# Splitting waits by tile of 128 rows, and moving them to the products of the half they stand for

### What does this kernel compute?

```python
# x (32, 256, 256), adj (32, 256, 256), nodemask (32, 256)
def L0(x, adj, W):                      # cat[x, adj @ x / deg] @ W.T, relu
    agg = einsum('bij,bjf->bif', adj, x) / maximum(adj.sum(-1), EPS)
    return relu(concat([x, agg], 2) @ W.T)
def L1(x, adj, W1, b1, g, be, W2, b2):  # two hypergraph convolutions, H = (adj != 0)
    h = layer_norm(relu(hconv(x, adj, W1, b1)), g, be)   # 512 hidden features
    return hconv(h, adj, W2, b2) + x
def L2(X, adj, mask, Wqk, Wv):
    q, k = split(X @ Wqk, 2); v = X @ Wv
    agg = einsum('bij,bjd->bid', adj, k * mask)
    w = scale * mask * einsum('bid,bid->bi', q, agg)
    return softmax(w, axis=1)[:, :, None] * v
def L3(X, A, Wv, bv, aw, ab, Wk, bk):   # attention-weighted transition T, three hops
    T = row_normalise(A * exp(leaky_relu(sj + si + ab)))
    return relu(X @ Wk[0] + bk[0] + T @ X @ Wk[1] + bk[1] + T @ T @ X @ Wk[2] + bk[2])
for L in (L0, L1, L2, L3):
    x = layernorm(x + L(x))
```

### What was edited?

The three terms of a product are now taken term by term over all k, not k by k, and the wait for the low part (`low_ready`) stands ahead of the last term of the first half. Semaphores that were raised once per batch, after both tiles of 128 rows (`s_x1`, `s_x2`, `s_x3`, `s_xo`, `s_qv`, `s_y2h`, `s_y2l`, `s_y01`), are raised once per tile, and some consumers wait for the tile that they need. The order of the stages and the number of products stay.

```diff
-            def product(out, lhs, rhs, k_tiles):
-                for k in range(k_tiles):
-                    (lh, ll), (rh, rl) = lhs(k), rhs(k)
-                    mm(out, lh, rh, k == 0, False)
-                    mm(out, lh, rl, False, False)
-                    last = mm(out, ll, rh, False, k == k_tiles - 1)
+            def product(out, lhs, rhs, k_tiles, rhs_last=False, low_ready=None):
+                last_terms = [(1, 0), (0, 1)] if rhs_last else [(0, 1), (1, 0)]
+                for n, (l, r) in enumerate([(0, 0)] + last_terms):
+                    if n == 2 and low_ready:
+                        low_ready()
+                    for k in range(k_tiles):
+                        last = mm(out, lhs(k)[l], rhs(k)[r], n == 0 and k == 0, n == 2 and k == k_tiles - 1)
                 return last
+            def at_first(m, wait):
+                return wait if m == 0 else None
...
             def l2_qv(b):                      # TensorE
                 first(b, c_w2)
-                ready(pe, s_x2tl, b)
                 ready(pe, s_x2th, b)
                 reuse(pe, s_x3tl, b)
                 for m, ps in enumerate((B2, A2)):
                     last = product(ps[:, :], lambda k: (x2th[:, k, cut(m)], x2tl[:, k, cut(m)]),
-                                   lambda k: (w2h[:, k, :], w2l[:, k, :]), KF)
+                                   lambda k: (w2h[:, k, :], w2l[:, k, :]), KF,
+                                   low_ready=at_first(m, lambda: ready(pe, s_x2tl, b)))
                     last.then_inc(s_qvmm, 1)
             def l2_agg(b):                     # TensorE
                 s = b.slot(RING)
-                ready(pe, s_x2ml, b)
                 ready(pe, s_x2mh, b)
-                ready(pe, s_qv, b)
+                pe.wait_ge(s_qv, b.count(KN, 1))
                 for m in range(KN):
                     last = product(tiles(B2)[:, m, :], lambda k: (ath[:, s, k, cut(m)], atl[:, s, k, cut(m)]),
-                                   lambda k: (x2mh[:, k, :], x2ml[:, k, :]), KN)
+                                   lambda k: (x2mh[:, k, :], x2ml[:, k, :]), KN, True,
+                                   at_first(m, lambda: ready(pe, s_x2ml, b)))
...
             def l2_qv(b):                      # ScalarE
                 for m, ps in enumerate((B2, A2)):
                     act.wait_ge(s_qvmm, b.count(KN, m + 1))
-                    last = copy(qv[:, m, :], ps[:, :])
-                last.then_inc(s_qv, 1)
+                    copy(qv[:, m, :], ps[:, :]).then_inc(s_qv, 1)
```

More of the change, by code:

```diff
@@ L368, in store @@
             def store(b):
-                ready(sp, s_xo, b)
+                sp.wait_ge(s_xo, b.count(KN, KN))
                 sp.dma_start(out_d[b.number(), :, :, :], xo[:, b.slot(2), :, :]).then_inc(stored[b.slot(2)], 16)
@@ L401, in spread, with transposes @@
                 return nc.tensor.transpose(out, column.to_broadcast([P, P]), ident[:, :])
-            def transposes(ps, src):
+            def transposes(ps, src, s_src, b):
                 for m in range(KN):
+                    pe.wait_ge(s_src, b.count(KN, m + 1))
                     for k in range(KF):
@@ L455, in l0_y @@
                 reuse(pe, s_r0, b)
-                ready(pe, s_x0tl, b)
                 ready(pe, s_x0th, b)
@@ L460, in l0_y @@
                     last = product(ps[:, :], lambda k: (x0th[:, k, cut(m)], x0tl[:, k, cut(m)]),
-                                   lambda k: (w0h[:, k, :], w0l[:, k, :]), KF)
+                                   lambda k: (w0h[:, k, :], w0l[:, k, :]), KF,
+                                   low_ready=at_first(m, lambda: ready(pe, s_x0tl, b)))
                     last.then_inc(s_y0mm, 1)
@@ L501, in l1_sx @@
                 ready(pe, s_ss, b)
-                ready(pe, s_x1, b)
+                pe.wait_ge(s_x1, b.count(KN, KN))
                 reuse(pe, s_u, b)
@@ L513, in l1_r @@
                 first(b, c_c2)
-                ready(pe, s_sxl, b)
                 ready(pe, s_sxh, b)
@@ L519, in l1_r @@
                                    lambda k: (w1h[:, k, cut(m)], w1l[:, k, cut(m)]),
-                                   lambda k: (sxh[:, k, :], sxl[:, k, :]), KF)
+                                   lambda k: (sxh[:, k, :], sxl[:, k, :]), KF, True,
+                                   at_first(m, lambda: ready(pe, s_sxl, b)))
                     if m % 2:
@@ L526, in l1_v @@
                 first(b, c_g)
+                pe.wait_ge(s_r1h2, b.count(2, 2))
                 ready(pe, s_r1l2, b)
-                ready(pe, s_r1l, b)
                 for m, ps in enumerate((A1, B1)):
                     product(ps[:, 0:NO], lambda k: (r1h[:, k, cut(m)], r1l[:, k, cut(m)]),
-                            lambda k: (gh[:, k, :], gl[:, k, :]), KH)
+                            lambda k: (gh[:, k, :], gl[:, k, :]), KH,
+                            low_ready=at_first(m, lambda: ready(pe, s_r1l, b)))
                 ready(pe, s_sq1, b)
@@ L547, in l2_tr @@
                 first(b, c_m2)
-                ready(pe, s_x2, b)
                 reuse(pe, s_esum, b)
-                transposes(A2, x2[:, b.slot(2), :, :]).then_inc(s_x2tr, 1)
+                transposes(A2, x2[:, b.slot(2), :, :], s_x2, b).then_inc(s_x2tr, 1)
             def l2_qv(b):
                 first(b, c_w2)
-                ready(pe, s_x2tl, b)
                 ready(pe, s_x2th, b)
@@ L582, in l3_tr @@
             def l3_tr(b):
-                ready(pe, s_x3, b)
-                transposes(B2, x3[:, b.slot(2), :, :]).then_inc(s_x3tr, 1)
+                transposes(B2, x3[:, b.slot(2), :, :], s_x3, b).then_inc(s_x3tr, 1)
             def l3_y2(b):
                 first(b, c_w3)
-                ready(pe, s_x3tl, b)
                 ready(pe, s_x3th, b)
@@ L593, in l3_y2 @@
                     last = product(ps[:, 0:NO], lambda k: (x3th[:, k, cut(m)], x3tl[:, k, cut(m)]),
-                                   lambda k: (w3h[:, k, 2 * F:3 * F + 2], w3l[:, k, 2 * F:3 * F + 2]), KF)
+                                   lambda k: (w3h[:, k, 2 * F:3 * F + 2], w3l[:, k, 2 * F:3 * F + 2]), KF,
+                                   low_ready=at_first(m, lambda: ready(pe, s_x3tl, b)))
                     last.then_inc(s_y2mm, 1)
@@ L598, in l3_si_rows @@
                 ready(pe, s_sji, b)
-                ready(pe, s_y2l, b)
+                pe.wait_ge(s_y2l, b.count(KN, 1))
                 for m in range(KN):
@@ L604, in l3_y01 @@
             def l3_y01(b):
-                ready(pe, s_y2l, b)
-                ready(pe, s_ez, b)
+                pe.wait_ge(s_y2l, b.count(KN, KN))
+                ready(pe, s_sji, b)
                 for m, ps in enumerate((A3, B3)):
+                    if m == 1:
+                        ready(pe, s_ez, b)
                     last = product(ps[:, :], lambda k: (x3th[:, k, cut(m)], x3tl[:, k, cut(m)]),
@@ L613, in l3_p2 @@
             def l3_p2(b):
-                ready(pe, s_all, b)
                 ready(pe, s_alh, b)
-                ready(pe, s_y2h, b)
-                ready(pe, s_y01, b)
+                pe.wait_ge(s_y2l, b.count(KN, KN))
                 for m, ps in enumerate((A3, B3)):
+                    pe.wait_ge(s_y01, b.count(KN, m + 1))
                     last = product(ps[:, 0:NO], lambda k: (alh[:, k, cut(m)], all_[:, k, cut(m)]),
-                                   lambda k: (y2h[:, k, :], y2l[:, k, :]), KN)
+                                   lambda k: (y2h[:, k, :], y2l[:, k, :]), KN,
+                                   low_ready=at_first(m, lambda: ready(pe, s_all, b)))
                 last.then_inc(s_p2mm, 1)
             def l3_p1(b):
-                ready(pe, s_z3l, b)
                 ready(pe, s_z3h, b)
@@ L629, in l3_p1 @@
                     last = product(tiles(A3)[:, m, :], lambda k: (alh[:, k, cut(m)], all_[:, k, cut(m)]),
-                                   lambda k: (z3h[:, k, :], z3l[:, k, :]), KN)
+                                   lambda k: (z3h[:, k, :], z3l[:, k, :]), KN, True,
+                                   at_first(m, lambda: ready(pe, s_z3l, b)))
                 last.then_inc(s_p1mm, 1)
@@ L650, in normalise @@
                 for m in range(KN):
-                    last = copy(out[:, m, :], norms[n].t[:, m, :], bias=norms[n].shift[:, m:m + 1],
-                                scale=norms[n].rs[:, m:m + 1])
-                last.then_inc(s_out, 1)
+                    copy(out[:, m, :], norms[n].t[:, m, :], bias=norms[n].shift[:, m:m + 1],
+                         scale=norms[n].rs[:, m:m + 1]).then_inc(s_out, 1)
             def high_w0():
@@ L693, in l0_z @@
                         reuse(act, s_azmm, b)
-                        reuse(act, s_x1, b)
+                        if b.follows(1):
+                            act.wait_ge(s_x1, b.count(KN, 0))
                     copy(zh[:, m, 0:F], ps[:, F:2 * F])
@@ L765, in l1_x2mh @@
             def l1_x2mh(b):
-                ready(act, s_x2, b)
```

(32 more changed lines are left out.)

### What did one profiled run look like?

How to read it: one execution, slowest core, us unless ns; L and a number is a source line. 1 busy time by engine, 2 the same in 40 slices (tenths; PEclk the granted TensorE clock), 3 DMA queues, 4 the chain that set the end, 5 groups by cost and what they waited for, 6 DMA issues and landing times.

```text
span 976.6 us, 18620 instructions
## 1 busy us (share of the span) xinstructions
PE 920.2 (94%) x5988; PEld 834.0 (85%) x5988; DVE 712.8 (73%) x2600; ACT 662.4 (68%) x1478; POOL 558.5 (57%) x677
## 2 busy tenths in 40 slices
PE   5889999999999999999999999999999999999864
PEld 4778898889989888998988899899889989988753
DVE  5467777778778777877777787787778778777652
ACT  3557777677777667777766777776667777666642
POOL 2344556665565666555566655556666555665532
PEclk9799999999999999999999999999999999999997
DMA  7101011111011111100111110011111001100000
GB/s 251 41 10 34 17 44 44 44 45 45 11 35 44 44 45 44 44 13 33 44 45 44 45 44 16 30 44 45 44 44 45 22 23 45 44 22 12 11 11 22
DMA packets 20656, 38.79 MB, mean 40 GB/s; under 512 B 2640, under 2 KB 3152, under 8 KB 20560
## 3 DMA queue, kind: packets, MB, share of 16 engines
q1 hardware_dynamic: 20560, 37.60, 11.4%
HBM read 29.21 MB, written 8.39 MB: 38 GB/s over the span
## 4 chain that ended last, share of the span: by engine, by line
PE 89%; DVE 4%; ACT 3%; issue 2%; DMA 1%; SPq 0%; POOL 0%; POOLq 0%; ACTq 0%; DVEq 0%
PE bank L380 86%; PE bank L407 3%; ACT qv L645 2%; PE bank L401 1%; DMA b_half<-in_b 1%; DVE norm_bn L865 0%; DVE y L1195 0%; ACT y L645 0%; DVE x2tl L882 0%; DVE t L1023 0%; SPq L336 0%; DVE w3l L882 0%; ACT r L740 0%; ACT w3h L645 0%; DVE sq L925 0%
## 5 line engine op out<-in xcount | busy, mean ns | idle before, releaser
L1289 POOL TENSOR_TENSOR t<-x,b_half 128x512 f32<-128x512 f32 x32 | 41.7, 1302 | 92.7 <-ACT x L645 82.8
L1249 POOL TENSOR_TENSOR norm_va<-norm_mv,eps_ln 128x2 f32<-128x2 f32 x128 | 35.4, 277 | 103.5 <-DVE norm_mv L872 101.5
L380 PE MATMUL bank<-w3h,x3th 128*128 128x258 f32 (+1 forms) x256 | 92.6, 362 | 2.1 <-DVE y L1195 1.1
L1256 POOL TENSOR_TENSOR norm_rstd<-norm_va,root 128x2 f32<-128x2 f32 x128 | 89.5, 699 | 7.8
L380 PE MATMUL bank<-w3h,x3tl 128*128 128x258 f32 (+1 forms) x256 | 87.8, 343 | 0.0
L380 PE MATMUL bank<-w3l,x3th 128*128 128x258 f32 (+1 forms) x256 | 87.5, 342 | 0.0
L645 ACT ACTIVATE z3h<-y 128x512 fp32r<-128x512 f32 x32 | 20.1, 630 | 93.8 <-DVE y L1186 93.8
L645 ACT ACTIVATE x<-t,norm_shift,norm_rstd 128x256 f32<-128x256 f32 x128 | 69.4, 592 | 9.3 <-DVE norm_shift L878 9.3
L380 PE MATMUL bank<-gh,r1h 128*128 128x258 f32 x256 | 74.0, 289 | 1.4 <-DVE r1l L882 1.4
L380 PE MATMUL bank<-sxh,w1h 128*128 128x256 f32 x256 | 72.4, 283 | 2.3 <-DVE sxl L882 2.1
L380 PE MATMUL bank<-gh,r1l 128*128 128x258 f32 x256 | 73.6, 287 | 0.0
(11 more groups left out here) (188 smaller groups left out, 3622.4 us busy)
## 6 DMA issues: line engine op xcount, KB each, us to landing
xm<-in_xm SPq DMA_DIRECT2D x32, 257.0 KB, 3.2
xt<-in_xt SPq DMA_DIRECT2D x32, 256.0 KB, 2.8
at<-in_at SPq DMA_DIRECT2D x32, 256.0 KB, 3.4
out<-xo SPq DMA_DIRECT2D x32, 256.0 KB, 2.0
w_raw<-in_w SPq DMA_DIRECT2D x1, 768.0 KB, 7.9
x<-in_w_l SPq DMA_DIRECT2D x1, 512.0 KB, 3.6
r<-in_w SPq DMA_DIRECT2D x1, 512.0 KB, 5.7
xo<-in_w SPq DMA_DIRECT2D x1, 512.0 KB, 6.2
```

Source lines behind the costliest of these rows:

```text
L380: return nc.tensor.matmul(out, lhs, rhs, start=start, stop=stop)
L1249: g.tensor_tensor(norms[n].va[:, :], norms[n].var, eps_ln[:, :], ALU.add).then_inc(norms[n].s_va.sem, 1)
L1256: g.tensor_tensor(norms[n].rs[:, :], norms[n].var if n == HIDDEN else norms[n].va[:, :], root[:, :], ALU.pow).then_inc(norms[n].s_rs.sem, 1)
L1289: g.tensor_tensor(t1[:, :, :], x1[:, :, :], b2_half[:, :].unsqueeze(1).to_broadcast([P, KN, F]), ALU.add).then_inc(s_x1b, 1)
```

### How long did it take before?

| what | value |
|---|---|
| median of three runs | 979.27 us (976.8 to 979.68) |
| the profiled execution: its own time, its span | 978.45 us, 976.6 us |
| TensorE busy: products, weight loads | 920.2 us (94%), 834.0 us (85%) |
| VectorE, ScalarE, GpSimd busy | 712.8 us (73%), 662.4 us (68%), 558.5 us (57%) |
| chain that ended last | PE 89%, DVE 4%, ACT 3%, issue 2%, DMA 1% |
| mean granted TensorE clock | 0.986 |

### What happened to the run time?

New time over old: 0.9687, so faster.

The changed kernel took 947.99 us (median of four runs, 947.83 to 948.15) where the kernel before took 979.07 us beside it: a ratio of 0.9687, 95% interval 0.9670 to 0.9703, or 31.1 us less.

A forecast was written before the change was run, and what follows sets the result against it. TensorE was taken to bound the steady state, held up at two places per batch; 0.47 + 0.2 = 0.67 us per batch, 21 us in 32, plus perhaps 1 or 2 for filling and draining, gave 957 us, range 950 to 969.

The forecast's parts named there:

- The main cause: Heads of l2_agg (both qv copies) and l2_qv (low part of x2): removing both waits gains 0.67 us per batch, 21 in 32.
- splitting a wait only pays where TensorE waits: All other split waits: they stand where TensorE did not wait and bring nothing.
- The way to slower: Fulfilled waits inside products break load overlap: eight of 0.2 us per batch cost 51 us, about 1009 us; slower, chance 0.04.
- the price of the wait for the copies: Head of l2_agg: 0.55 us idle weight load less an estimated 0.08 for switching from transposes to products, 0.47 us per batch.
- the other wait: Head of l2_qv, waiting for the low part of x2: 0.17 us idle load, 0.2 us lost per batch by the starts.
- another 1 or 2 us: Filling and draining the pipeline, where halves can start earlier: may give 1 or 2 us more.

### Why was the prediction right in its mechanism and too small in its size?

The change made the kernel faster by 31.1 us, from 979.07 to 947.99 us; 957 us had been forecast, with 950 as the lower bound.

**The main cause was named rightly.** TensorE was busy all the time in steady state but for two places of each batch: the aggregation product of the third layer waited until ScalarE had copied both halves of the product ahead of it, though it writes into the bank of the first half alone, and that product in turn waited at its head for the low part of its operand. With only these two waits changed (the second needs its product in the new order), everything else as before, the kernel took 954.45 us, 24.1 us of the 31.1, and a batch took 27.63 us instead of 28.42, exactly as in the changed kernel. The first of the two alone gave 959.55 us. The Trainium skill says on its page Perfetto Trace Analysis, section Optimizing Scalar/DVE Operations, that where these engines are not saturated but cause bubbles on others, breaking up instructions may let work be completed sooner. This case is of that kind (ScalarE was busy 68% of the span) but no instruction had to be broken up, so it does not test the advice itself: the copies were two instructions already (0.60 us each), and only the signal after the first one was new.

**The prediction said that splitting a wait only pays where TensorE waits, and that held in steady state.** With all the other waits split by tile, but every wait for a low part at the head of its product and the aggregation product waiting for both copies, a batch took 28.43 us as ever. With the terms of the products in the new order and no wait moved, the kernel took 979.57 us against 979.55: the order is worth nothing by itself.

**The way to slower did not come.** It was that a wait inside a product, though fulfilled, might cost 0.2 us of overlap eight times a batch, 51 us in all. With all eight waits for low parts moved inside and nothing else split, the kernel took 968.23 us, 11.3 us less; the steps between products stayed at 0.12 and 0.23 us. The product that the fear was drawn from had a wait that was not fulfilled: its load had stood idle for 0.17 us.

**The first step that failed is the price of the wait for the copies: 0.47 us per batch was put down, 0.58 was measured.** The idle time of the weight load was read, 0.55 us, and 0.08 us were taken off for the change from transposes to products, for which no row was given. There is such a cost, 0.07 us, but it lies after the start of the aggregation product, whose first step takes 0.19 us and the next 0.12, in both kernels (the whole product takes 1.49 us before, 1.50 us after), and was never part of the wait. By the distance between starts the wait cost 0.721 less 0.136 us. For the other wait 0.2 us were put down, though the starts that the prediction read give 516.20 less 515.97 us, 0.23, and 0.24 was measured. Together the two are 0.83 us per batch where 0.67 was forecast; with small losses elsewhere 0.80 us remain. The run with these two waits alone gained 24.1 us, not 21. That error by itself would have left the time, 954.45 us, inside the stated range.

**The second step that failed is "another 1 or 2 us" for filling and draining.** The changed kernel is 6.5 us faster than the one with the two waits alone, at the same 27.63 us per batch, and the difference lies at the ends: 1.3 us before the first aggregation, 5.0 us after the thirtieth. Between the profiled executions of the kernel before and the changed one the ends gave 5.9 us of 30.6. There the pipeline has fewer batches to fill TensorE's list with, so waits that are hidden in steady state lie open: from the thirtieth aggregation on TensorE's products waited 17.3 us with two waits changed and 11.2 us with all of them. The prediction had said that the other split waits "bring nothing"; they, and the low wait of the last product that was moved, bring this, once per execution. With 3 us too little in the two waits and about 5 too little at the ends, the 9 us between 957 and 948 are told but for about one, which is within what executions of one kernel differ by.

**What stays open.** The gains of the parts run alone (20.0 us for the half copy, 11.3 for the low waits, 3.05 for the other splits) sum to 34.4 us, 3.3 more than the whole. Two of these profiled executions, that of the half copy and that of the other splits, won about 2 us before the first aggregation at a mean clock of TensorE of 0.95 there, where the kernel before had 0.90; the edit of the first does not act there, so some of the surplus is of that kind. The clock goes with the time of whole executions too: of fourteen of the kernel before, the quickest, 977.76 us, had a mean clock of 0.989, and the slowest, 981.08 us, one of 0.981. It also differs at the end: from the thirtieth aggregation on the kernel before had 0.92, that with the two waits alone 0.88, and though two waits fewer should have saved it 1.6 us there, it took 87.81 us against 87.45. All four executions of the changed kernel had 0.982 or 0.983 over the whole. Why the clock differs was not found.

### What carries over to other kernels?

Look where the saturated engine waits in every round, and ask whether what it waits for is what it needs: here a signal raised after the second of two copies held TensorE up by 0.58 us in each batch, 19 us over 32 batches, and no instruction had to be added or taken away to be rid of it. Price such a wait by the distance from start to start of the stages around it, not by the idle time of one queue. And price waits that are hidden in steady state for the filling and draining of the pipeline as well: in a kernel of 32 rounds that was about a fifth of the gain.

### What did the runs show of the hardware?

A wait at the head of a product costs more than the idle time of the products shows. For the low part of x2 the products' rows from 300 to 700 us had no wait at all, the weight loads' rows 0.17 us per batch, and the starts 0.24 us; for the copies of qv the three were 0.34, 0.55 and 0.58 us. The load goes ahead of its product when nothing holds it: in the timeline of the changed kernel the load of l2_qv's first product starts at 528.45 us and the product at 528.56, the load of w2l's product at 528.80 and the product at 529.03.

```profile
528.45 0.31 PEld L380 LDWEIGHTS bank<-w2h,x2th 128*128 128x128 f32 x2
...
528.80 0.42 PEld L380 LDWEIGHTS bank<-w2l,x2th 128*128 128x128 f32 x2
...
529.03 0.62 PE L380 MATMUL bank<-w2l,x2th 128*128 128x512 f32 x2
```

The Trainium skill, page TensorE: Matmul & The Clock Gate, section Architectural detail: the array is 16× 32×32, not 1× 128×128, says that TensorE's queue can pull weight loads ahead of products in flight. The 0.23 us here agree. In the kernel before, the wait at the head of l2_qv held the load back together with the product; both start at 515.86 us, and the step to the second product, at 516.20, is 0.34 us in place of 0.23:

```profile
515.86 0.19 PEld L380 LDWEIGHTS bank<-w2h,x2th 128*128 128x128 f32 x1 [0.17 <-DVE x2tl L882]
```

So the lead of 0.11 us was lost there on top of the wait. At l2_agg, behind transposes, there was none to lose: its load starts 0.03 us ahead of the product in both kernels (519.64 and 519.67 us before, 531.66 and 531.69 after).

TensorE's clock in the filling of the pipeline differed between kernels whose instructions are still the same there. The table by stretches, first of the kernel before, then of the one with the half of qv alone (us, busy time of PE, PEld, DVE, ACT, POOL, granted clock, DMA share, GB/s):

```profile
25.00:30.00 5.00, 5.00 (x14) 4.13 (x15) 1.95 (x8) 1.81 (x5) 1.89 (x4) 0.50 0.47 161
40.00:45.00 5.00, 2.70 (x14) 2.29 (x13) 2.79 (x8) 3.47 (x8) 3.55 (x5) 0.68 0.00 0
45.00:50.00 5.00, 5.00 (x27) 4.82 (x26) 0.81 (x7) 0.54 (x2) 1.87 (x2) 0.64 0.18 52
```

```profile
25.00:30.00 5.00, 4.81 (x17) 3.83 (x17) 2.11 (x9) 1.96 (x5) 2.04 (x4) 0.66 0.45 161
40.00:45.00 5.00, 3.38 (x19) 3.17 (x20) 2.23 (x4) 2.36 (x6) 4.55 (x5) 0.79 0.00 0
45.00:50.00 5.00, 5.00 (x26) 4.22 (x26) 1.92 (x10) 1.77 (x5) 2.67 (x3) 0.87 0.22 52
```

From 25 to 30 us the kernel before had a granted clock of 0.50, the lower level of 1.2 GHz, throughout, and its row counts 14 products; in the other the clock rose within the stretch, to 0.66 in the mean, and the row counts 17. The products of 512 columns are 0.43 us apart at the lower level and 0.23 us at the higher one. From 20 to 25 us, ahead of it, TensorE's products had been busy for 2.51 us in the kernel before and 2.40 us in the other, so this does not tell the two apart. The first l2_agg, where the edit of that kernel first acts, comes at 66 us; by the product ahead of it the kernel was 1.98 us ahead. A difference of 2 us between two kernels here can thus be one of the clock at the start.
